# Clamps of the deformable stage parted and moved; eight buffers for the snake's result in the residual stage

### Which function is being tuned?

```python
# the snake's residual: relu of its group norm, added to the layer's input
x3 = x2 + relu(group_norm(snake_conv(...)))
# deformable 3x3 convolution: each of the 9 taps samples at an offset of its own
offsets = conv2d(x, offset_w, offset_b); mod = sigmoid(conv2d(x, mod_w, mod_b))
sy = base_y + off[:, 0]; sx = base_x + off[:, 1]
sampled = (1 - wy) * ((1 - wx) * g00 + wx * g01) + wy * ((1 - wx) * g10 + wx * g11)
out = einsum('bckp,ock->bop', sampled, weight) * mod.mean(axis=1) + bias
```

### Which lines change?

The clamp of the offsets of a step, three instructions with one semaphore behind the last, is parted into that of the row tile (`clip_y`) and those of the two column tiles and of the tile of the ninth tap (`clip_x`), each with a semaphore. In the loop they stand no longer ahead of the second pair products but on either side of the last product. TensorE waits for the one ahead of the row spread and for the other ahead of the column spread. In the residual stage the number of buffers for the function's result goes from two to eight where there is an inner input; the first eight loads of it are issued in turn with the loads of the base, and the other eight behind all of them. The residual stage without an inner input keeps two buffers.

```diff
@@ -866,13 +866,14 @@
     with ExitStack() as ctx:
         s = Space(nc, ctx, f"residual{g}{func.name}")
         xg = s.sb("x", [P, H, W])
-        act_out = [s.sb(f"act{i}", [P, UR, W]) for i in range(2)]
+        SLOTS = 2 if inner is None else 8
+        act_out = [s.sb(f"act{i}", [P, UR, W]) for i in range(SLOTS)]
         st = s.sb("stats", [P, 2 * NU, 6])
         mv = s.sb("mean_var", [P, 2])
         std = s.sb("std", [P, 1])
         coef = s.sb("coef", [P, 2])
         loaded = [s.sem(f"loaded{i}") for i in range(NU)]
-        inner_loaded = [s.sem(f"inner_loaded{i}") for i in range(2)]
+        inner_loaded = [s.sem(f"inner_loaded{i}") for i in range(SLOTS)]
         chain = s.sem("vector_chain")
         act_ready = s.sem("act_ready")
         sum_ready = s.sem("sum_ready")
@@ -885,11 +886,13 @@
         @block.sync
         def _(sp):
             for u in range(NU):
-                if inner is not None:
-                    if u >= 2:
-                        sp.wait_ge(sum_ready, u - 1)
-                    sp.dma_start(act_out[u % 2][:, :, :], inner[:, u * UR:(u + 1) * UR, :]).then_inc(inner_loaded[u % 2], 16)
+                if inner is not None and u < SLOTS:
+                    sp.dma_start(act_out[u][:, :, :], inner[:, u * UR:(u + 1) * UR, :]).then_inc(inner_loaded[u], 16)
                 sp.dma_start(xg[:, u * UR:(u + 1) * UR, :], base_v[:, u * UR:(u + 1) * UR, :]).then_inc(loaded[u], 16)
+            if inner is not None:
+                for u in range(SLOTS, NU):
+                    sp.wait_ge(sum_ready, u - SLOTS + 1)
+                    sp.dma_start(act_out[u % SLOTS][:, :, :], inner[:, u * UR:(u + 1) * UR, :]).then_inc(inner_loaded[u % SLOTS], 16)
 
         @block.gpsimd
         def _(pool):
@@ -906,14 +909,14 @@
         def _(act):
             for u in range(NU):
                 if inner is not None:
-                    act.wait_ge(inner_loaded[u % 2], 16 * (u // 2 + 1))
-                    src = act_out[u % 2][:, :, :]
+                    act.wait_ge(inner_loaded[u % SLOTS], 16 * (u // SLOTS + 1))
+                    src = act_out[u % SLOTS][:, :, :]
                 else:
                     act.wait_ge(loaded[u], 16)
                     if u >= 2:
                         act.wait_ge(sum_ready, u - 1)
                     src = xg[:, u * UR:(u + 1) * UR, :]
-                act.activation(act_out[u % 2][:, :, :], src, func, bias=bias, scale=scale).then_inc(act_ready, 1)
+                act.activation(act_out[u % SLOTS][:, :, :], src, func, bias=bias, scale=scale).then_inc(act_ready, 1)
             act.wait_ge(var_ready, 1)
             act.activation(std[:, :], mv[:, 1:2], ACT.Sqrt, bias=k.eps[:, :]).then_inc(std_ready, 1)
             act.wait_ge(coef_ready, 1)
@@ -932,7 +935,7 @@
                 dve.wait_ge(loaded[u], 16)
                 dve.wait_ge(act_ready, u + 1)
                 v = xg[:, u * UR:(u + 1) * UR, :]
-                dve.tensor_tensor(v, v, act_out[u % 2][:, :, :], ALU.add).then_inc(sum_ready, 1)
+                dve.tensor_tensor(v, v, act_out[u % SLOTS][:, :, :], ALU.add).then_inc(sum_ready, 1)
                 dve.wait_ge(sum_ready, u + 1)
                 for i in range(2):
                     ins = dve.bn_stats(st[:, 2 * u + i, :], xg[:, u * UR + i * HALF:u * UR + (i + 1) * HALF, :].rearrange("p h w -> p (h w)"))
@@ -1935,7 +1938,8 @@
         cleared = s.sem("cleared")
         ones_set = s.sem("ones_set")
         loaded = [s.sem(f"loaded{i}") for i in range(2)]
-        clipped = s.sem("clipped")
+        y_clipped = s.sem("y_clipped")
+        x_clipped = s.sem("x_clipped")
         y_spread = s.sem("y_spread")
         x_spread = s.sem("x_spread")
         last_spread = s.sem("last_spread")
@@ -2053,7 +2057,7 @@
                 for pair in range(2):
                     if i == 0:
                         if pair == 0:
-                            pe.wait_ge(clipped, u + 1)
+                            pe.wait_ge(y_clipped, u + 1)
                         if u > 0:
                             pe.wait_ge((hat_ready, mod_kept)[pair], u)
                     else:
@@ -2064,6 +2068,8 @@
 
             def spread_x(u, i):
 
+                if i == 0:
+                    pe.wait_ge(x_clipped, u + 1)
                 for pair in range(2):
                     pe.wait_ge(y_kept, 4 * u + 2 * i + pair + 1)
                     for at in range(2):
@@ -2198,13 +2204,19 @@
             dve.wait_ge(ones_set, 1)
             dve.wait_ge(cleared, 2)
 
-            def clip(u):
+            def clip(u, kinds, done):
 
                 dve.wait_ge(loaded[u % 2], LOADS * (u // 2 + 1))
-                for kind, tile, nt in ((0, 0, 2), (1, 2, 1), (2, 3, 1)):
+                for kind, tile, nt in kinds:
                     x = cp[u % 2][:, tile:tile + nt, :].rearrange("p t n -> p (t n)")
                     ins = dve.tensor_scalar(x, x, k.clip[:, kind, 0:1], k.clip[:, kind, 1:2], ALU.max, ALU.min)
-                ins.then_inc(clipped, 1)
+                ins.then_inc(done, 1)
+
+            def clip_y(u):
+                clip(u, ((1, 2, 1),), y_clipped)
+
+            def clip_x(u):
+                clip(u, ((0, 0, 2), (2, 3, 1)), x_clipped)
 
             def turn_patches(u):
                 dve.wait_ge(step_ready, u + 1)
@@ -2234,12 +2246,14 @@
                 dve.scalar_tensor_tensor(xr[u % 2][:, :, :], mod[u % 2][:, :, 0:W], k.vec('L3_conv_bias'), xr[u % 2][:, :, :], ALU.add,
                                          ALU.add).then_inc(out_done, 1)
 
-            clip(0)
+            clip_y(0)
+            clip_x(0)
             turn_patches(0)
             products(0, 0)
             products(0, 1)
             product_last(0)
-            clip(1)
+            clip_y(1)
+            clip_x(1)
             for u in range(NB4):
                 more = u + 1 < NB4
                 if more:
@@ -2247,11 +2261,14 @@
                     products(u + 1, 0)
                 if u > 0:
                     finish(u - 1)
-                if u + 2 < NB4:
-                    clip(u + 2)
                 if more:
                     products(u + 1, 1)
+                if u + 2 < NB4:
+                    clip_y(u + 2)
+                if more:
                     product_last(u + 1)
+                if u + 2 < NB4:
+                    clip_x(u + 2)
             finish(NB4 - 1)
```

### What did one profiled run look like?

The page is one execution under the profiler, slowest core; times in us unless marked ns, Lnnn a source line. Parts: engine busy times, 40 slices in busy tenths (PEclk is TensorE's granted clock), DMA queues, the critical chain, the costliest instruction groups (busy, mean ns, idle before and its releaser), DMA issues. The chain is left out here.

```text
span 3483.1 us, 86393 instructions
## 1 busy us (share of the span) xinstructions
PE 2587.9 (74%) x38569; PEld 1522.5 (44%) x38569; DVE 2105.3 (60%) x2867; ACT 1818.8 (52%) x1855; POOL 1148.6 (33%) x788
## 2 busy tenths in 40 slices
PE   1773838375999809599999927499993468999998
PEld 1763313124777603255555512277772124555554
DVE  5996766844555466366666566355554645666664
ACT  1211735663555538366656647355553655665565
POOL 0220000104555317444444310155541364334441
PEclk7886969687999959699999968699997787999999
DMA  2455030411111172122222250111115321222221
GB/s 59 129 152 155 1 97 16 177 18 26 33 26 31 37 279 42 47 73 75 75 70 73 70 207 7 27 27 27 30 30 195 122 52 59 72 72 73 72 71 54
DMA packets 213124, 257.74 MB, mean 74 GB/s; under 512 B 79188, under 2 KB 141192, under 8 KB 210696
## 3 DMA queue, kind: packets, MB, share of 16 engines
q1 hardware_dynamic: 203528, 218.58, 21.9%
q0 software_dynamic: 9216, 33.56, 2.4%
HBM read 153.52 MB, written 98.57 MB: 72 GB/s over the span
## 5 line engine op out<-in xcount | busy, mean ns | idle before, releaser
L2049 PE MATMUL dense_spread<-dense_cp,kept_spread_yx 32*128 32x512 f32 x2432 | 524.0, 707 | 137.2 <-DVE dense_hat L2220 67.3
L1320 ACT ACTIVATE snake_samp<-snake_s 128x1024 f32<-128x1024 f32 x320 | 321.0, 1023 | 299.8 <-PE snake_s L1250 299.6
L2220 DVE TENSOR_TENSOR dense_hat<-dense_spread,dense_hat 128x1024 f32<-128x1024 f32 x256 | 301.1, 1218 | 227.5 <-PE dense_spread L2049 227.3
L1383 DVE TENSOR_SCALAR snake_hat<-snake_spread 128x1024 f32<-128x1024 f32 x256 | 301.5, 1219 | 205.2 <-PE snake_spread L1228 205.2
L2151 ACT ACTIVATE dense_hat<-dense_spread 128x1024 f32<-128x1024 f32 x256 | 248.7, 1022 | 320.2 <-PE dense_spread L2049 316.3
L2097 PEld LDWEIGHTS dense_s<-dense_hat,dense_xt 64*64 64x64 f32 x11264 | 288.3, 141 | 154.3 <-issue 104.4
L1250 PE MATMUL snake_s<-snake_hat,snake_xt 64*64 64x128 f32 x10240 | 337.5, 274 | 19.3 <-ACT snake_samp L1320 19.0
L2171 ACT ACTIVATE dense_samp<-dense_s 128x864 f32<-128x864 f32 (+1 forms) x384 | 299.2, 833 | 93.6 <-PE dense_s L2097 93.5
L2097 PE MATMUL dense_s<-dense_hat,dense_xt 64*64 64x108 f32 x11264 | 332.3, 269 | 0.5
L1250 PEld LDWEIGHTS snake_s<-snake_hat,snake_xt 64*64 64x64 f32 x10240 | 285.0, 133 | 85.9 <-issue 42.2
L657 PE MATMUL dcnoff_acc<-dcnoff_low,kept_w_off 128*64 128x512 f32 x384 | 173.7, 607 | 198.9 <-DVE dcnoff_high L647 194.2
(11 more groups left out here) (315 smaller groups left out, 4878.6 us busy)
## 6 DMA issues: line engine op xcount, KB each, us to landing
dense_cp<-offs SPq DMA_DIRECT2D x576, 56.0 KB
x<-blur_x SPq DMA_DIRECT2D x16, 1024.0 KB, 5.1
gateconv_xn<-x SPq DMA_DIRECT2D x16, 1024.0 KB, 11.0
pre<-snake_ob SPq DMA_DIRECT2D x32, 512.0 KB, 3.9
dense_xr<-x SPq DMA_DIRECT2D x64, 256.0 KB, 3.2
out<-dense_xr SPq DMA_DIRECT2D x64, 256.0 KB, 2.5
dense_cp<-offs SPq DMA_DIRECT2D x256, 48.0 KB
offs<-dcnoff_cm SPq DMA_DIRECT2D x64, 144.0 KB
```

The costliest lines, as they stand in the source:

```text
L1320: act.activation(samp[u % 2][:, :, i * MS:(i + 1) * MS, :, :].rearrange("p b m t h -> p b (m t h)"), sample_at(u, i)[:, :, :], ACT.Copy).t ...
L1383: ins = dve.tensor_scalar(strided(hat[u % 2][:, 0:1], GUARD + (4 * tau + 2 * half) * SW * SR, [[8, 2], [SW * SR, 2], [SR, SW], [1, 8]]), s ...
L2049: return pe.matmul(bank[:, :], k.spread_yx[r, kind, :], cp[u % 2][r, tile, :], start=True, stop=True)
L2220: dve.tensor_tensor(h, p_hat[pair][:, :, :].rearrange("p t (r x) -> p (t r) x", x=W), h, ALU.mult).then_inc(main_ready, 1)
```

### How fast was the old version?

| what | value |
|---|---|
| time, median of 3 runs | 3482.6 us (3479.66 to 3482.98) |
| the profiled execution: its own time | 3484.76 us |
| its span | 3483.1 us |
| busy: PE, DVE, ACT, POOL | 2587.9, 2105.3, 1818.8, 1148.6 us |
| dense stage, second group: transposes of DVE, first and last of 28 intervals | 2914.21 and 3422.20 us, so 18.14 us each |
| shortest and longest of these intervals | 16.91 and 20.28 us |
| granted PE clock, 2880 to 3460 us | 0.91 |
| granted PE clock, 3000 to 3004.9, to 3010, to 3024 us | 0.92, 0.50, 0.97 |
| residual stage with the snake's result, second group: first load, last sum's end, end of the normalization | 2651.80, 2725.27, 2734.01 us |

### What was predicted before the run?

The prediction took the dense deformable stage to be bound by TensorE, its matmuls hiding the other engines. From 3482.6 us it took off 58 for the dense steps and 12 for the residual stages: 3412 us, range 3385 to 3445.

### Did it help?

New time over old: 0.9537, so faster.

The kernel after the change takes 3321.4 us (median of 4 runs, 3319.73 to 3324.55) where the one before took 3481.5 beside it: a ratio of 0.9537, 95% interval 0.9524 to 0.955, 160 us less. The profiled execution has a span of 3319.5 us. The page of the kernel after: busy times, the granted clock (the share of its full clock that the chip granted TensorE) in 40 slices, the chain by engine, and the spread's matmuls of the dense stage (busy, mean ns, idle before them and what ended it); then the same matmuls in the page of before.

What follows compares the result with a forecast made beforehand.

Steps and rivals of the forecast that it cites:

- The mechanism: Dense stage: load wait (1.38 us) and clamps (1.73 us) ahead of the last pair products idle TensorE 1.70 us, granted clock 0.50.
- a step of 17.2 us after the change: Dense stages: all steps become short, mean 18.14 us to about 17.2, 0.94 us times 62 steps, 58 us less.
- The slower outcome: Dense stage: column clamps delay patches and TensorE's sampling 0.3 to 0.5 us a step, about 3514 us; chance of slower 0.04.
- The residual stage: 12 us forecast: Snake's residual stage: deeper buffers save about 6 us in each of two stages, 12 us.
- gaps at the start closed: Snake's residual stage: deeper buffers close gaps at the start, part of about 6 us a stage.
- the tail would overlap with stores: Snake's residual stage: reads run ahead of stores, so the 8.7 us tail from the last sum overlaps with stores.
- the step that deeper buffers can't add bandwidth: Snake's residual stage: at a DMA share of 1.00 and 370 GB/s, deeper buffers can't add bandwidth.

### Why the prediction missed

The kernel became 160 us faster, 3481.5 to 3321.4, where 3412 with a range of 3385 to 3445 was forecast. The main cause is that in 60 steps of the two dense stages the clamps, with the wait for their load, stood ahead of the second pair products that TensorE needs next: a step took 18.14 us in the second stage and takes 15.71. With the clamps moved and the residual stage as before, the kernel took 3338.0 us, 138 less than the kernel before beside it.

**The mechanism held.** The prediction said that the load's wait and the clamps ahead of the products make TensorE idle and its granted clock fall behind the idle time, and that both clamps fit into waits of DVE elsewhere. After the change TensorE waits for no product from the third step of a stage on, and neither clamp waits. The kernel before with four of a step's fifteen loads left out, so that the clamps in their old place wait for nothing, took 3370.2 us in one run, with steps of 16.28 us: the wait with what hung on it is 1.86 of the 2.43 us that a step lost, the clamps' own time 0.57, as nearly as a kernel with less traffic can tell.

**The term that was mis-sized: a step of 17.2 us after the change.** The prediction took the short steps of before, 16.9 to 17.4 us, for what a step takes without a wait, and counted 0.94 us times 62, or 58 us. The step after the change is 15.71 us, so that it should have been about 2.30 us (18.01 to 15.71, the mean over 28 steps of each stage) times 62, or 143. The prediction saw the clock fall behind the long step's idle time, but gave that no price of its own. The short steps were no floor, for two reasons.

They carried low clock or a wait of their own. Of the 28 steps of the second stage 13 took at most 17.39 us. In ten of them the granted clock was 0.90 to 0.96, since a fall reached into them: one ran from 3004 to 3011 us, over the transpose at 3007.49 that parts a long step from a short one. The other three, 17.27 to 17.39 us long, had the full clock, but their clamps did wait for the load, and TensorE idled 1.24 to 1.35 us; in the one that begins at 3024.86 us:

```profile
3038.59 2.25 PE L2049 MATMUL dense_spread<-dense_cp,kept_spread_yx 32*128 32x512 f32 x6 [1.35 <-DVE dense_hat L2220]
```

A run shows the first of these by itself: with 3.09 us of needless DVE work in every second step of the kernel after, the steps without any of it took 16.22 to 17.45 us, not 15.71, and the kernel took 3447.4 us.

And they carried the clamps. The prediction said that the products lose next to nothing where the clamps don't wait. With the wait gone and the clamps left in place, PE's idle time was only 0.24 us, but the step took 16.28 us, 0.57 more than without them. The idle time in the rows shows less than half of that. The six spread matmuls behind the wait take 2.25 us there and 1.99 after, another 0.26; the last 0.07 us these rows do not explain.

The trace had most of the number. In the 28 steps of the second stage before, 508 us, TensorE was idle for 30.9 us, 1.10 us a step, and its granted clock was at 0.50 for 64.8 us. The Trainium skill, page TensorE: Matmul & The Clock Gate, section Terms, takes throttled time multiplied by the share of clock pulses left out as its price, so half of it where the clock is halved. An estimate by that page is 32.4 us, or 1.16 us a step. Beside the idle time that makes 2.26 us, where a step lost 2.43. Two other kernels bear the rule out. With 1.97 us of needless DVE work ahead of the products in each step of the kernel after, 24.25 us at the low clock in 350 are an estimate of 0.59 us a step by that page, and the steps are 17.06 us on average and 16.52 at full clock, 0.54 more. With 3.09 us of it in every second step, 0.90 us of idle time and, by that page, half of 2.68 us at the low clock give an estimate of 17.95 us for the step; its mean is 17.99.

**The rivals.** The slower outcome, by column clamps that delay the transpose and through it the sampling, didn't come: with all clamps behind the last product the transpose starts another 0.46 us later, and the kernel takes 3323.0 us. So the parting of row and column clamps is worth nothing that can be measured; only their leaving the place ahead of the products is.

**The residual stage: 12 us forecast, about 16 measured.** The two traces give 7.7 and 8.0 us from the first load of this stage to the first of the dense stage, and the medians with and without the buffers differ by 16.6. Of the two reasons given, one held: gaps at the start closed, and in the first ten us of the first group's stage the transfers moved 318 GB/s, 234 before. The other, that the tail would overlap with stores, didn't: the normalization ends 8.75 us after the last sum ends, 8.74 before. The gain lies ahead of the tail, where the last sum ends 65.1 us after the first load instead of 73.2. And the step that deeper buffers can't add bandwidth failed: with the transfers busy all along, they moved 420 GB/s in a stretch of 20 us in which reads lead, 370 before. What share of that is due to the order of reads and stores, and what to the number of transfers under way, was not tried.

**Left open.** Why the clock falls after some waits and not after others. With TensorE waiting 0.49 us in each step it fell seven times in 350 us, with 0.24 us never, with 1.6 us in every step only six times, and with 1.81 us in every second step ten times and for longer. The sum of the waits does not order these kernels; that the steps between are free of waits seems to lengthen the falls, but no run here tells what sets them off.

### What carries over to other kernels?

Where the granted clock of the limiting engine is below 1 on average, the fastest steps of a trace need be no floor: look whether a fall of the clock or a wait reaches into them, and count half of the time spent at half of the clock as part of the gain. An instruction that waits for a load belongs behind the work that the limiting engine waits for: here the products stood behind a clamp that waited 1.38 us, and TensorE idled 1.70. Whether such an instruction is split mattered less than what stands behind it (3323.0 us unsplit, 3321.4 split). Work that leaves the limiting engine idle for only a quarter of a microsecond a step cost twice that here (0.24 and 0.57 us).

### What did the runs show of the hardware?

The cost of a delay is not in proportion to it. Work of 3.09 us on DVE ahead of the products cost 137 us when it stood in all 62 steps and 126 us when it stood in 30 of them: with the steps between left free TensorE waited less, 18.0 us in 350 instead of 30.3, but the time at the level of 1.2 GHz rose from 20.25 to 54.75 us. And a stage of matmuls that came without any gap stayed at 2.4 GHz from its third step to its end, in both groups: 455 us at a granted clock of 1.00, where the same matmuls with 30.9 us of idle time in 508 had 0.94.
